# Folded query weights kept in two full blocks of 128 rows

**Trace summary.** The page is one execution under the profiler, slowest core; times in us unless marked ns, Lnnn a source line. Parts: engine busy times, 40 slices in busy tenths (PEclk is TensorE's granted clock), DMA queues, the critical chain, the costliest instruction groups (busy, mean ns, idle before and its releaser), DMA issues. The chain is left out here.

```text
span 1829.7 us, 27402 instructions
## 1 busy us (share of the span) xinstructions
PE 1699.7 (93%) x8874; PEld 1226.0 (67%) x8874; DVE 1088.5 (59%) x2490; ACT 848.9 (46%) x1609; POOL 707.4 (39%) x736
## 2 busy tenths in 40 slices
PE   6799996999978999999999999879979999999998
PEld 5578885788766666666666666458765555458886
DVE  3545657999717766777767777335557677510222
ACT  3355655444215555555555555334215556653321
POOL 1112212444646655656655566267101121222321
PEclk9799998999988999999999999889979999999999
DMA  7322222321110000010000000066342233132111
GB/s 223 123 76 85 73 68 66 74 65 34 46 35 7 18 18 18 18 35 18 18 18 18 24 30 12 23 189 202 113 92 51 54 79 70 42 86 74 41 52 47
DMA packets 113276, 111.54 MB, mean 61 GB/s; under 512 B 40032, under 2 KB 78400, under 8 KB 113152
## 3 DMA queue, kind: packets, MB, share of 16 engines
q1 hardware_dynamic: 110016, 106.10, 20.7%
q10 hardware_dynamic: 3136, 3.87, 0.6%
HBM read 82.39 MB, written 27.39 MB: 60 GB/s over the span
## 5 line engine op out<-in xcount | busy, mean ns | idle before, releaser
L1336 POOL TENSOR_SCALAR a_p<-a_p,a_rinv 128x640 f32<-128x640 f32 (+7 forms) x256 | 190.3, 746 | 174.4 <-DVE a_rinv L1262 173.4
L1254 DVE CUSTOM_DVE_ANT_0 a_sm<-ps,maskb 128x640 f32<-128x640 f32 (+7 forms) x256 | 192.6, 752 | 92.2 <-PE ps L1198 88.6
L1293 ACT ACTIVATE a_p<-a_sm,a_nmax 128x640 f32<-128x640 f32 (+7 forms) x256 | 198.5, 776 | 102.1 <-DVE a_nmax L1254 99.4
L2151 DVE CUSTOM_DVE_ANT_0 ga_sm<-ps,strip 128x640 f32<-128x640 f32 (+1 forms) x224 | 163.2, 754 | 81.2 <-PE ps L2058 79.6
L2171 ACT ACTIVATE ga_pt<-ps 128x1024 f32<-128x1024 f32 (+1 forms) x192 | 147.8, 810 | 110.7 <-PE ps L2081 110.0
L1210 PE MATMUL ps<-ident,a_p 128*128 128x128 f32 x1152 | 172.9, 275 | 6.3 <-DVE a_pt L1269 6.0
L1225 PE MATMUL ps<-a_pt,vst 128*64 128x512 f32 (+3 forms) x768 | 155.0, 514 | 1.8 <-DVE a_pt L1269 1.1
L1210 PEld LDWEIGHTS ps<-ident,a_p 128*128 128x128 f32 x1152 | 133.6, 141 | 28.9 <-DVE a_pt L1269 8.3
L2211 POOL TENSOR_SCALAR_AFFINE_SELECT ga_pt<-ga_pt 128x512 f32<-128x512 f32 x64 | 40.6, 635 | 289.1 <-ACT ga_pt L2171 289.1
L1305 ACT COPY a_pt<-ps 128x512 f32<-128x512 f32 x128 | 74.2, 579 | 166.2 <-PE ps L1210 111.6
L1198 PE MATMUL ps<-kh,lq_qh 128*128 128x512 f32 (+3 forms) x384 | 135.3, 406 | 13.8 <-DVE a_nmax L1254 10.1
(11 more groups left out here) (314 smaller groups left out, 4026.4 us busy)
## 6 DMA issues: line engine op xcount, KB each, us to landing
ctx_d<-a_ctxst SPq DMA_DIRECT2D x16, 512.0 KB, 2.9
ctxn<-ctx_d SPq DMA_DIRECT2D x32, 256.0 KB, 3.5
ctxn<-wvo_d SPq DMA_DIRECT2D x32, 256.0 KB, 4.5
ga_qst<-qkd SPq DMA_DIRECT2D x42, 128.0 KB, 4.2
f_wr<-in_L_ffn_w SPq DMA_DIRECT2D x20, 256.0 KB, 2.6
x<-in_L_attn_hidden_states SPq DMA_DIRECT2D x16, 256.0 KB, 4.4
op_wo<-in_L_attn_o_w SPq DMA_DIRECT2D x8, 512.0 KB, 4.5
ix_w<-in_L_attn_idx_wq_w SPq DMA_DIRECT2D x64, 64.0 KB, 1.9
```

Source lines behind the costliest of these rows:

```text
L1254: dve.tensor_tensor_reduce(out=sm[kind][:, 0:w], in0=slots[kind][:, 0:w], in1=maskb[:, MASK_OFF[t]:MASK_OFF[t + 1]], scale=-scale, scalar= ...
L1293: act.activation(p[kind][:, v // 2 % 2, 0:w], sm[kind][:, 0:w], ACT.Exp, bias=nmax[:, v % 4:v % 4 + 1], scale=-1.0, accum_out=rsum[:, v % ...
L1336: pool.tensor_scalar(mine, mine, rinv[:, v % 4:v % 4 + 1], 1.0, ALU.mult, ALU.mult).then_inc(norm_done, 1)
L2151: dve.tensor_tensor_reduce(out=sm[kind][:, 0:w], in0=slots[kind][:, 0:w], in1=strip[:, S - w:], scale=-1.0, scalar=3.0e38, op0=ALU.add, op ...
```

**Starting point.**

| what | value |
|---|---|
| time, median of 3 runs | 1829.48 us (1827.89 to 1831.11) |
| time of the profiled execution | 1831.44 us, its span 1829.7 us |
| PE busy in the span | 1699.7 us (93%), 8874 matmuls |
| DVE, ACT, POOL busy | 1088.5, 848.9, 707.4 us (59%, 46%, 39%) |
| mean DMA rate | 61 GB/s, 111.54 MB in all |
| chain that ended last, by engine | PE 10%, DVE 0% |

**Task.**

```python
q_lat = rmsnorm(hidden @ q_a_w, q_a_norm_w)                  # 192 ranks
q = (q_lat @ q_b_w).reshape(b, s, H, 192)                    # q_nope: 128, q_pe: 64 per head
kv = (rmsnorm(kv_lat, kv_a_norm_w) @ kv_b_w)                 # k_nope: 128, v: 128 per head
scores = (q_nope @ k_nope.T + rope(q_pe) @ rope(k_pe).T) * QKD ** -0.5
out = softmax(where(topk_mask & causal, scores, -inf)) @ v @ o_w
```

**Modification.** The last 64 ranks are loaded into rows 0 to 63 and again into rows 64 to 127 of the second block (a third transfer for each pair), and every turn, fold product, rotary copy and query product works on 128 rows. `wabs_d` holds [128, 512] per pair; one transfer stores it, and one fetches it. The product of the low weights now also has the low part of the latent in rows 64 to 127.

```diff
-QCH = (P, QR - P)
+QLOAD = ((0, 0, 0, P), (1, 0, P, QR), (1, QR - P, P, QR))
...
-                    for k, n in enumerate(QCH):
-                        sp.dma_start(wq[0:n, s, k], wq_v[j][k * P:k * P + n, :]).then_inc(raw_in[s], 16)
+                    for k, at, r0, r1 in QLOAD:
+                        sp.dma_start(wq[at:at + r1 - r0, s, k], wq_v[j][r0:r1, :]).then_inc(raw_in[s], 16)
...
-                        for k, n in enumerate(QCH):
-                            at = a * QR + k * P
-                            ins = pe.transpose(ps[:, bank_t, at:at + n], wq[0:n, s, k, a * QKD:a * QKD + NOPE],
-                                               ident[0:n, 0:n])
+                        for k in range(2):
+                            at = a * PAIR + k * P
+                            ins = pe.transpose(ps[:, bank_t, at:at + P], wq[:, s, k, a * QKD:a * QKD + NOPE], ident[:, :])
...
-                            pe.matmul(ps[0:n, bank_abs, at:at + 64], wTq[:, s, a, k * P:k * P + n],
+                            pe.matmul(ps[:, bank_abs, at:at + 64], wTq[:, s, a, k * P:k * P + P],
                                       wTkv[:, s, 0, a * 64:a * 64 + 64], start=True, stop=True)
...
-                    act.copy(wTq[:, s].rearrange("p a n -> p (a n)"), ps[:, bank_t, 0:2 * QR]).then_inc(wT_done, 1)
+                    act.copy(wTq[:, s].rearrange("p a n -> p (a n)"), ps[:, bank_t, 0:2 * PAIR]).then_inc(wT_done, 1)
...
-                    for k, n in enumerate(QCH):
-                        ins = act.copy(wabs[0:n, s, k, :, 0:64],
-                                       ps[0:n, bank_abs, k * P:(k + 1) * P].rearrange("p (a n) -> p a n", a=2))
-                    ins.then_inc(abs_done, 1)
+                    act.copy(wabs[:, s, :, :, 0:64], ps[:, bank_abs, 0:PAIR].rearrange(
+                        "p (k a n) -> p k a n", k=2, a=2)).then_inc(abs_done, 1)
...
-                    for k, n in enumerate(QCH):
-                        act.dma_start(wabs_d[j][k * P:k * P + n], wabs[0:n, s, k].rearrange("p a n -> p (a n)")).then_inc(
-                            abs_out[s], 16)
+                    act.dma_start(wabs_d[j], wabs[:, s].rearrange("p k a n -> p (k a n)")).then_inc(abs_out[s], 16)
...
-                     (wh[:, 1, a], xq[:, 1, at]), (wl[0:n, 1, a], xq[0:n, 1, at]))
+                     (wh[:, 1, a], xq[:, 1, at]), (wl[:, 1, a], xq[:, 1, at]))
...
-            n = QR - P
-            sp.dma_start(wraw[:, 0].rearrange("p a n -> p (a n)"), wabs_d[pair][0:P, :]).then_inc(raw_in, 16)
-            for r0 in (0, n):
-                sp.dma_start(wraw[r0:r0 + n, 1].rearrange("p a n -> p (a n)"), wabs_d[pair][P:QR, :]).then_inc(raw_in, 16)
+            sp.dma_start(wraw[:, :, :, :].rearrange("p c b n -> p (c b n)"), wabs_d[pair]).then_inc(raw_in, 16)
...
-    wabs_d = scratch("wabs_d", (H // 2, QR, 2 * P))
+    wabs_d = scratch("wabs_d", (H // 2, P, 2 * PAIR))
```

More of the change, by code:

```diff
@@ L132, in opening @@
         wo = cf.sb("op_wo", [P, NO, 2, D])
-        wTq = cf.sb("op_wTq", [P, NS, 2, QR])
+        wTq = cf.sb("op_wTq", [P, NS, 2, PAIR])
         wTkv = cf.sb("op_wTkv", [P, NS, 2, P])
@@ L203, in _ @@
                 ix["landed"] = [(strip_in, 16)] + [(out[k], n * len(range(k, NP, NS)))
-                                                   for out, n in ((abs_out, 32), (vo_out, 16)) for k in range(NS)]
+                                                   for out, n in ((abs_out, 16), (vo_out, 16)) for k in range(NS)]
             @block.tensor
@@ L217, in turn_w @@
                     s = j % NS
-                    pe.wait_ge(raw_in[s], START + 64 * (j // NS + 1))
+                    pe.wait_ge(raw_in[s], START + 80 * (j // NS + 1))
                     if j:
@@ L315, in take @@
                     if j >= NS:
-                        act.wait_ge(abs_out[s], START + 32 * (j // NS))
+                        act.wait_ge(abs_out[s], START + 16 * (j // NS))
                         act.wait_ge(vo_out[s], START + 16 * (j // NS))
-                    for k, n in enumerate(QCH):
-                        ins = act.copy(wabs[0:n, s, k, :, 0:64],
-                                       ps[0:n, bank_abs, k * P:(k + 1) * P].rearrange("p (a n) -> p a n", a=2))
-                    ins.then_inc(abs_done, 1)
+                    act.copy(wabs[:, s, :, :, 0:64], ps[:, bank_abs, 0:PAIR].rearrange(
+                        "p (k a n) -> p k a n", k=2, a=2)).then_inc(abs_done, 1)
                     act.copy(wvo[:, s], ps[:, bank_vo, :]).then_inc(vo_done, 1)
@@ L450, in copy_rotary @@
                     s = j % NS
-                    pool.wait_ge(raw_in[s], START + 64 * (j // NS + 1))
+                    pool.wait_ge(raw_in[s], START + 80 * (j // NS + 1))
                     if j >= NS:
-                        pool.wait_ge(abs_out[s], START + 32 * (j // NS))
-                    for k, n in enumerate(QCH):
-                        pair = wq[0:n, s, k].rearrange("p (a m) -> p a m", a=2)[:, :, NOPE:].rearrange(
+                        pool.wait_ge(abs_out[s], START + 16 * (j // NS))
+                    for k in range(2):
+                        pair = wq[:, s, k].rearrange("p (a m) -> p a m", a=2)[:, :, NOPE:].rearrange(
                             "p a (n e) -> p a e n", e=2)
-                        pool.tensor_copy(wabs[0:n, s, k, :, 64:96], pair[:, :, 0, :])
-                        ins = pool.tensor_copy(wabs[0:n, s, k, :, 96:128], pair[:, :, 1, :])
+                        pool.tensor_copy(wabs[:, s, k, :, 64:96], pair[:, :, 0, :])
+                        ins = pool.tensor_copy(wabs[:, s, k, :, 96:128], pair[:, :, 1, :])
                     ins.then_inc(pe_copied, 1)
@@ L507, in index_scores @@
         fo = c.sb("ix_fo", [P, 2, D])
-        fTq = c.sb("ix_fTq", [P, 2, QR])
+        fTq = c.sb("ix_fTq", [P, 2, PAIR])
         fTkv = c.sb("ix_fTkv", [P, 2, P])
@@ L538, in load_fold @@
                 def load_fold(i):
-                    for k, n in enumerate(QCH):
-                        sp.dma_start(fq[0:n, k], fq_v[i + LATE][k * P:k * P + n, :]).then_inc(fqkv_in, 16)
+                    for k, at, r0, r1 in QLOAD:
+                        sp.dma_start(fq[at:at + r1 - r0, k], fq_v[i + LATE][r0:r1, :]).then_inc(fqkv_in, 16)
                     for a in range(2):
@@ L547, in store_fold @@
                     sp.wait_ge(abs_done, START + i + 1)
-                    for k, n in enumerate(QCH):
-                        sp.dma_start(wabs_d[i + LATE][k * P:k * P + n, :],
-                                     wabs[0:n, k].rearrange("p a n -> p (a n)")).then_inc(abs_out, 16)
+                    sp.dma_start(wabs_d[i + LATE], wabs[:, :, :, :].rearrange("p k a n -> p (k a n)")).then_inc(
+                        abs_out, 16)
                     sp.wait_ge(vo_done, START + i + 1)
@@ L564, in _ @@
                 store_fold(NP - 1)
-                sp.wait_ge(abs_out, START + 32 * NP)
+                sp.wait_ge(abs_out, START + 16 * NP)
                 sp.wait_ge(vo_out, START + 16 * NP)
@@ L572, in copy_rotary @@
                 def copy_rotary(i):
[L573 to L576, removed]
+                    pool.wait_ge(fqkv_in, START + i * 80 + 80)
+                    pause(pool, abs_out, i * 16, rot_passed)
+                    for k in range(2):
+                        pair = fq[:, k].rearrange("p (a m) -> p a m", a=2)[:, :, NOPE:].rearrange(
                             "p a (n e) -> p a e n", e=2)
-                        pool.tensor_copy(wabs[0:n, k, :, 64:96], pair[:, :, 0, :])
-                        ins = pool.tensor_copy(wabs[0:n, k, :, 96:128], pair[:, :, 1, :])
+                        pool.tensor_copy(wabs[:, k, :, 64:96], pair[:, :, 0, :])
+                        ins = pool.tensor_copy(wabs[:, k, :, 96:128], pair[:, :, 1, :])
                     ins.then_inc(rot_done, 1)
@@ L597, in turn_fold @@
                 def turn_fold(i):
-                    pe.wait_ge(fqkv_in, START + i * 64 + 64)
+                    pe.wait_ge(fqkv_in, START + i * 80 + 80)
                     pe.wait_ge(abs_done, START + i)
@@ L601, in turn_fold @@
                     for a in range(2):
-                        for k, n in enumerate(QCH):
-                            at = a * QR + k * P
-                            pe.transpose(ps[:, 4, at:at + n], fq[0:n, k, a * QKD:a * QKD + NOPE], ident[0:n, 0:n])
+                        for k in range(2):
+                            at = a * PAIR + k * P
+                            pe.transpose(ps[:, 4, at:at + P], fq[:, k, a * QKD:a * QKD + NOPE], ident[:, :])
                     pe.transpose(ps[:, 5, 0:P], fkv[:, 0:NOPE], ident[:, :])
@@ L610, in fold @@
                     for a in range(2):
-                        for k, n in enumerate(QCH):
+                        for k in range(2):
                             at = 2 * P + (2 * k + a) * 64
-                            pe.matmul(ps[0:n, 5, at:at + 64], fTq[:, a, k * P:k * P + n], fTkv[:, 0, a * 64:a * 64 + 64],
```

(9 more changed lines are left out.)

**Forecast.** TensorE was taken to set the pace in the index stage and attention. Attention 10, index stage 5.6 and opening 2 us summed to 17 to 18; after softmax waits, 14 us off 1829.5 gave 1815 us, between 1805 and 1825.

**After the run.** New time over old: 0.9894, so faster.

The kernel after took 1809.22 us (median of 4 runs, 1806.88 to 1811.28) against 1828.68 us before (1825.33 to 1831.11): a ratio of 0.9894, 95% interval 0.9874 to 0.9915, or 19.5 us less. The profiled execution's span went from 1829.7 to 1809.6 us.

The account below looks back on a forecast made before the run.

Parts of the forecast that it names:

- A product of 64 rows costs no more by itself: Query pieces: the changed shape costs time; the follow-up's rival, a 64-row product slower by itself, meant 13 to 18 us.
- 0.11 us saved on the way into the 64-row product of all 64 query pieces, 0.1 us on the way out in the half that scores follow, 10 us in the attention: Attention query products: entry saving 7 us over 64 pieces, exit saving 3 us over about 32, together 10 us less.
- Some of the sum turns into waits for the softmax chain: Whole kernel: of 17 to 18 us TensorE time saved, some becomes waits for the softmax chain, leaving 14 us.
- 14 us in all, after a discount of 4 us from a sum of 17 to 18: Whole kernel: 17 to 18 us of TensorE time, less waits for the softmax chain, takes 14 us off 1829.5.
- 0.4 us for a pair's turns: Opening and index stage: four alternating turns take 0.94 us, four equal ones 0.5 us; 0.4 us saved per pair.
- 0.3 us for a pair's fold product: Fold product of each pair, which alternates shapes too: put at 0.3 us saved.
- 5.6 us in the index stage: Index stage: savings in turns and fold products of eight pairs give 5.6 us.
- 2 us in the opening, one more load hidden: Opening: eight pairs give perhaps 2 us, as TensorE also waits for loads and copies; added 96 KB load mostly hidden.
- The single store and fetch count as nothing: Transfers of each pair's folded weights: one store and one fetch counted as no saving.
- The clock could take the gain back: Attention: a granted clock lower by 0.02 loses 14 us, ending near 1834 us; slower given chance 0.04.

**Why the prediction held in the sum and missed in some terms.**

The main cause of the 19.5 us (1828.7 to 1809.2) is a stall of TensorE at each change between 128 and 64 rows of weights: the load for the new shape is not hidden behind the product before it. It is shown by order alone: with two of the five products of each query piece on 64 rows, the kernel took 1831.2 us with the two side by side and 1855.2 us with them apart, with the same products. The change takes the 64-row shape out of 64 query pieces (10.8 us by this line of the change alone) and out of 32 turns, and the time follows. The Trainium skill, page "TensorEngine Tiling (Array Packing)", section "Key Properties", says that changing the tiling mode drains TensorE; the traces agree for the rows, where the 64-row load starts 0.36 us after the load path fell idle. The Trainium skill, page "TensorE: Matmul & The Clock Gate", section "LDWEIGHTS (loading the stationary operand)", says that a load's time goes by columns and not by rows; the traces of the query and fold products agree, 182 ns at the least where half of the loads have 64 rows, 187 where all have 128, and 132 for loads of 64 columns.

- *A product of 64 rows costs no more by itself.* Right: a second one beside the first left the time at 1.0007 of before (0.9994 to 1.002).
- *0.11 us saved on the way into the 64-row product of all 64 query pieces, 0.1 us on the way out in the half that scores follow, 10 us in the attention.* The mechanism was right and the size of the way out too small. The way in is 0.10 us. The way out is another 0.10 us ahead of a weighted sum, where none was counted, and about 0.28 us ahead of scores (1.80 us became 1.42 us up to the third score product, of which 0.10 is the way in). TensorE's busy time in the attention fell by 15.4 us, not by 10.
- *Some of the sum turns into waits for the softmax chain.* Right in kind: TensorE's idle time in the attention rose from 14.85 to 20.35 us, chiefly in waits for VectorE to empty the banks of the turned probabilities (4.7 to 8.9 us). So the attention was 9.9 us shorter. That the forecast of 10 us for it fits is luck, the meeting of two misses: a saving too small and a loss not yet taken off.
- *14 us in all, after a discount of 4 us from a sum of 17 to 18.* Here the step failed that made the total too high by 6 us, 1815 against 1809.2: the loss to waits was taken from terms that were already too small. With the discount the attention stood at about 6 us, and it gave 9.9.
- *0.4 us for a pair's turns.* Right, slightly more: from the first turn to the next score product 1.06 us became 0.58 us, and with the turns only grouped by rows 0.77 us.
- *0.3 us for a pair's fold product.* The stall was there, and its size was near: from the start of its first record to that of its last, the fold took 0.99 us before and 0.73 us after. The step that failed is the end of the group, which was not looked at. The products of the output weights behind it have 64 columns of weights; before, the fold ended in that shape, and after, it ends in 128 columns, so the way from its last record to the next score product grew from 1.01 to 1.21 us. A pair gained 0.06 us (2.00 to 1.94), not 0.3; no run changed the fold alone. The fold changes between 128 and 64 columns, and not rows. The Trainium skill, page "TensorEngine Tiling (Array Packing)", section "Key Properties", says that a change of tiling mode drains TensorE; the traces agree for the columns too, in the fold and ahead of a weighted sum, where the load of 64 columns begins only with its product, after 0.36 us of an idle load path.
- *5.6 us in the index stage.* 5.8 measured, and the near match is luck. From the first turn to the last, the stage is 4.4 us shorter (184.1 to 179.7): 0.48 us for each of eight pairs' turns, 0.06 us for each fold. Another 1.2 us lie ahead of the first turns (7.7 to 6.5 us) and go with the granted clock, a mean of 0.64 there before and 0.78 after: TensorE was part of the time at the lower of its two levels, 1.2 GHz, and between 90 and 97 us it was busy for 3.26 us before (clock 0.50) and 6.99 us after (0.79). With two stores and three fetches for each pair put back into the kernel after, the same stretch took 7.6 us at a mean of 0.65, though all turns had 128 rows.
- *2 us in the opening, one more load hidden.* 3.0 measured (79.5 to 76.5), with scatter: the stretch took 79.5, 79.5, 79.9 and 81.7 us in the four profiles of kernels in which it is unchanged, and 77.8 us with the whole change but two stores and three fetches for each pair. So there is a gain, and its size stays open; the added load was not tried alone.
- *The single store and fetch count as nothing.* Right: with two stores and three fetches for each pair put back the ratio to before was 0.9895, with the whole change 0.9894.
- *The clock could take the gain back.* It did not: 0.99 in the attention before and after.

**What to carry to other kernels.**

Look at the distance between the starts of neighbouring products on TensorE, and at whether each weight load starts ahead of its product (here a load that started only with its product, after 0.24 to 0.36 us of an idle load path, marked a change of shape). Give all products of a stretch the same number of weight rows, where padding or a duplicate streams no more columns; where that cannot be had, put the ones of equal shape side by side. Look at the shape of what comes next, too: in the fold 0.26 us were saved inside the group and 0.20 us came back at its end. And do not count on the whole saving: in the attention here 9.9 of 15.4 us were left, since TensorE then waited more for VectorE.

**What was not expected of the hardware.**

A change of rows is felt for two products, not one: behind it the first comes 0.43 us after its forerunner and the next 0.16 us later, where the same products without a change come after 0.23 and 0.06 us. So a visit to the 64-row shape in the middle of 128-row products cost 0.38 us, more than the 0.23 us that a product of 512 columns takes at that clock. The single 64-row product fits this: its way out is 0.43 us, late by both changes, while behind two of them in a row it is 0.33 us, as the second has taken a part of the delay (0.34 us after the first).

And a change of columns stalls as well, in the fold from 128 to 64 and back, and ahead of the weighted sums (0.32 us to the first product with 64 columns, 0.23 us between two of 128).
